# Three rotating PSUM banks for an expert's gate and up products, the down products two steps behind

### Which function is being tuned?

```python
x = x + tanh(g_xattn[0]) * L0_xattn(layernorm(x), ctx_2048, ...)
x = x + tanh(g_ffn[0])   * L0_ffn(layernorm(x), router_w, w_gate, w_up, w_down)
...
def L0_ffn(x, router_w, w_gate, w_up, w_down):        # E, K, I = 32, 8, 96
    probs = softmax(x @ router_w.T)
    rw, sel = top_k(probs, K);  rw = rw / sum(rw)
    for e in range(E):
        w_e = sum(where(sel == e, rw, 0))
        acc += (silu(x @ w_gate[e]) * (x @ w_up[e])) @ w_down[e] * w_e
```

### Which lines change?

The three products' banks rotate: the k-th of the products gate(0), up(0), gate(1), up(1), ... goes to bank k modulo 3. So gate(n) takes the bank of up(n-2) and waits for hw(n-2); up(n) takes the bank of gate(n-1) and waits for gated(n-1). The down products of a step are issued two steps later instead of one, and ScalarE's cast to h_hi and GpSimd's subtraction for h_lo one step later. The chain from tanh to hw is computed in place in one tile h of three buffers, and h_hi and h_lo have three buffers. The high parts of the next gate and up weights wait for the up products instead of the down products. The tail and the addition of a block's result move one step back. In attention the statistics of the tokens go from pair 1 to 4, their normalisation from pair 3 to 6.

```diff
-STATS_AT, NORM_AT = 1, 3
+STATS_AT, NORM_AT = 4, 6
-START = [PASS * (b // 2 + 1) + 1 + (12 if b < B - 2 else 5) * (b % 2) for b in range(B)]
+START = [PASS * (b // 2 + 1) + 2 + (12 if b < B - 2 else 5) * (b % 2) for b in range(B)]
-    GATE, UP, ACCS, SPARE = (0, 1), 2, 3, (5, 6, 7)
+    PAIR, ACCS, SPARE = (0, 1, 2), 3, (5, 6, 7)
+    def gate_bank(n):
+        return bank(PAIR[2 * n % 3])
+    def up_bank(n):
+        return bank(PAIR[(2 * n + 1) % 3])
 # TensorE
                     if n >= 2:
-                        pe.wait_ge(gated, n - 1)
-                    split_products(bank(GATE[n % 2]), x_products(n, 0), check=True).then_inc(gate_ready, 1)
+                        pe.wait_ge(hw_done, n - 1)
+                    split_products(gate_bank(n), x_products(n, 0), check=True).then_inc(gate_ready, 1)
...
                     if n:
-                        pe.wait_ge(hw_done, n)
-                    split_products(bank(UP), x_products(n, 1), check=True).then_inc(up_ready, 1)
+                        pe.wait_ge(gated, n)
+                    split_products(up_bank(n), x_products(n, 1), check=True).then_inc(up_ready, 1)
...
-                    if 1 <= n <= NST:
-                        down(n - 1)
+                    if 2 <= n < NST + 2:
+                        down(n - 2)
 # ScalarE
+                def high_part(n):
+                    act.wait_ge(hw_done, n + 1)
+                    if n >= 3:
+                        act.wait_ge(down_done, n - 2)
+                    act.copy(h_hi[n % 3][:, :], h[:, n % 3, :]).then_inc(hhi_done, 1)
...
                     if G >= 2:
-                        act.wait_ge(down_done, GT * (G - 1))
+                        act.wait_ge(*((up_ready, GT * (G - 1)) if i < 2 else (down_done, GT * (G - 1))))
...
-                        act.activation(sg[:, n % 2, :], bank(GATE[n % 2]), ACT.Tanh, scale=0.5).then_inc(tanh_done, 1)
-                        act.wait_ge(hw_done, n + 1)
-                        act.copy(h_hi[n % 2][:, :], hw[:, n % 2, :]).then_inc(hhi_done, 1)
+                        act.activation(h[:, n % 3, :], gate_bank(n), ACT.Tanh, scale=0.5).then_inc(tanh_done, 1)
+                    if 1 <= n <= NST:
+                        high_part(n - 1)
 # VectorE
-                        dve.scalar_tensor_tensor(gg[:, :], sg[:, n % 2, :], 1.0, bank(GATE[n % 2]), ALU.add, ALU.mult
-                                                 ).then_inc(gated, 1)
+                        part = h[:, n % 3, :]
+                        dve.scalar_tensor_tensor(part, part, 1.0, gate_bank(n), ALU.add, ALU.mult).then_inc(gated, 1)
...
-                        dve.tensor_tensor(hw[:, n % 2, :], gw[:, :], bank(UP), ALU.mult).then_inc(hw_done, 1)
+                        dve.tensor_tensor(part, part, up_bank(n), ALU.mult).then_inc(hw_done, 1)
...
-                    if n and n % PASS == 0 and n <= NST:
+                    if n >= PASS and n % PASS == 1 and n < NST + 2:
                         add_experts(n // PASS - 1)
 # GpSimd
+                    if 1 <= n <= NST:
+                        low_part(n - 1)
```

More of the change, by code:

```diff
@@ L1067, in experts_tail @@
         lo = [[m.sb(f"wlo_{n}{i}", [P, GW], F32R) for n in "gud"] for i in range(2)]
[L1068 to L1073, removed]
+        h = m.sb("h", [P, 3, BLK], F32)
+        h_hi = [m.sb(f"h_hi{i}", [P, BLK], F32R) for i in range(3)]
+        h_lo = [m.sb(f"h_lo{i}", [P, BLK], F32R) for i in range(3)]
         wabs = m.sb("wabs", [P, 2 * QUARTERS], F32)
@@ L1353, in down @@
                         r = slice(t * P, (t + 1) * P)
-                        mm = split_products(ps[:, c:c + D], [(h_hi[n % 2][:, r], hi[G % 2][2][:, d]),
-                                                             (h_hi[n % 2][:, r], lo[G % 2][2][:, d]),
-                                                             (h_lo[n % 2][:, r], hi[G % 2][2][:, d])],
+                        mm = split_products(ps[:, c:c + D], [(h_hi[n % 3][:, r], hi[G % 2][2][:, d]),
+                                                             (h_hi[n % 3][:, r], lo[G % 2][2][:, d]),
+                                                             (h_lo[n % 3][:, r], hi[G % 2][2][:, d])],
                                             first=(s == 0 and t % 2 == 0), last=(s == PASS - 1))
@@ L1562, in _ @@
                         act.wait_ge(gate_ready, n + 1)
-                        if n >= 2:
-                            act.wait_ge(gated, n - 1)
-                        act.activation(sg[:, n % 2, :], bank(GATE[n % 2]), ACT.Tanh, scale=0.5).then_inc(tanh_done, 1)
-                        act.wait_ge(hw_done, n + 1)
-                        if n >= 2:
-                            act.wait_ge(down_done, n - 1)
-                        act.copy(h_hi[n % 2][:, :], hw[:, n % 2, :]).then_inc(hhi_done, 1)
+                        if n >= 3:
+                            act.wait_ge(h_ready, n - 2)
+                        act.activation(h[:, n % 3, :], gate_bank(n), ACT.Tanh, scale=0.5).then_inc(tanh_done, 1)
+                    if 1 <= n <= NST:
+                        high_part(n - 1)
+                    if n < NST:
                         if n // GT + 1 < NG:
@@ L1777, in _ @@
                         dve.wait_ge(tanh_done, n + 1)
-                        dve.scalar_tensor_tensor(gg[:, :], sg[:, n % 2, :], 1.0, bank(GATE[n % 2]), ALU.add, ALU.mult
-                                                 ).then_inc(gated, 1)
+                        part = h[:, n % 3, :]
+                        dve.scalar_tensor_tensor(part, part, 1.0, gate_bank(n), ALU.add, ALU.mult).then_inc(gated, 1)
                         dve.wait_ge(gated, n + 1)
                         dve.wait_ge(wb_in[n % 3], 32 * (n // 3 + 1))
-                        dve.tensor_tensor(gw[:, :], gg[:, :], wb[n % 3][:, :], ALU.mult).then_inc(weighed, 1)
+                        dve.tensor_tensor(part, part, wb[n % 3][:, :], ALU.mult).then_inc(weighed, 1)
                         dve.wait_ge(weighed, n + 1)
                         dve.wait_ge(up_ready, n + 1)
-                        if n >= 2:
-                            dve.wait_ge(h_ready, n - 1)
-                        dve.tensor_tensor(hw[:, n % 2, :], gw[:, :], bank(UP), ALU.mult).then_inc(hw_done, 1)
+                        dve.tensor_tensor(part, part, up_bank(n), ALU.mult).then_inc(hw_done, 1)
                     for what in SIDE[n]:
                         side(what)
-                    if n and n % PASS == 0 and n <= NST:
+                    if n >= PASS and n % PASS == 1 and n < NST + 2:
                         add_experts(n // PASS - 1)
@@ L1802, in inverse_root, with low_part @@
                     pool.tensor_tensor(o, v, half_pow[:, 0:n].unsqueeze(2), ALU.pow).then_inc(*done[0])
+                def low_part(n):
+                    pool.wait_ge(hhi_done, n + 1)
+                    if n >= 3:
+                        pool.wait_ge(down_done, n - 2)
+                    pool.tensor_tensor(h_lo[n % 3][:, :], h[:, n % 3, :], h_hi[n % 3][:, :].bitcast(F32), ALU.subtract
+                                       ).then_inc(h_ready, 1)
                 def split_low(G, i):
```

### What did one profiled run look like?

The page is one execution under the profiler, slowest core; times in us unless marked ns, Lnnn a source line. Parts: engine busy times, 40 slices in busy tenths (PEclk is TensorE's granted clock), DMA queues, the critical chain, the costliest instruction groups (busy, mean ns, idle before and its releaser), DMA issues. The chain is left out here.

```text
span 1604.2 us, 27309 instructions
## 1 busy us (share of the span) xinstructions
PE 1386.9 (86%) x10102; PEld 998.8 (62%) x10109; DVE 1127.1 (70%) x1963; ACT 869.7 (54%) x1292; POOL 512.6 (32%) x482
## 2 busy tenths in 40 slices
PE   6999999999999999999993688899888888888653
PEld 4766666666666666666542577677767666767532
DVE  5467776777776867778783468767586868686766
ACT  2466766666665666756772243443545454545435
POOL 2111121221211212102111356665555555555200
PEclk8999999999999999999996699999999999999975
DMA  5875928649378385682841654544333333433000
GB/s 128 174 143 102 129 93 147 120 102 134 100 116 131 107 131 117 100 142 89 128 66 49 213 145 111 138 108 107 109 83 112 90 111 96 116 91 109 7 7 14
DMA packets 175858, 173.06 MB, mean 108 GB/s; under 512 B 94469, under 2 KB 142798, under 8 KB 175726
## 3 DMA queue, kind: packets, MB, share of 16 engines
q1 hardware_dynamic: 173982, 166.93, 48.5%
q0 software_dynamic: 1536, 4.33, 0.9%
q10 hardware_dynamic: 208, 0.05, 0.0%
HBM read 136.37 MB, written 34.88 MB: 107 GB/s over the span
## 5 line engine op out<-in xcount | busy, mean ns | idle before, releaser
L771 ACT ACTIVATE probs<-ps 128x1024 f32<-128x1024 f32 (+1 forms) x416 | 402.9, 1030 | 74.9 <-PE ps L689 73.5
L919 DVE TENSOR_SCALAR probs<-probs,pmax 128x1024 f32<-128x1024 f32 (+1 forms) x416 | 329.3, 819 | 59.9 <-ACT probs L771 56.4
L703 PE MATMUL ps<-probs,vaug 128*32 128x256 f32 (+1 forms) x3328 | 226.7, 387 | 7.8 <-DVE probs L919 6.2
L1569 ACT CAST h_hi<-hw 128x512 fp32r<-128x512 f32 x96 | 59.6, 620 | 315.0 <-DVE hw L1787 306.2
L1845 POOL TENSOR_TENSOR h_lo<-hw,h_hi 128x512 fp32r<-128x512 f32 x96 | 133.2, 1387 | 264.9 <-ACT h_hi L1569 264.9
L1004 POOL TENSOR_TENSOR phisum<-phisum,phi 128x256 f32<-128x256 f32 x96 | 72.6, 756 | 435.0 <-DVE phi L890 435.0
L689 PE MATMUL ps<-qstk,kstk 48*128 48x256 f32 (+1 forms) x1664 | 162.2, 308 | 7.0 <-ACT probs L771 4.2
L689 PEld LDWEIGHTS ps<-qstk,kstk 48*128 48x128 f32 (+1 forms) x1664 | 112.4, 182 | 80.4 <-issue 59.8
L567 PE MATMUL ps<-wvk_hi,ctxT 128*128 128x512 f32 (+1 forms) x416 | 159.0, 423 | 2.4 <-DVE ctxT L869 1.9
L1778 DVE SCALAR_TENSOR_TENSOR gg<-sg,ps 128x512 f32<-128x512 f32 x96 | 65.2, 679 | 130.9 <-ACT sg L1565 130.9
L1318 PE MATMUL ps<-whi_d,h_hi 128*128 128x256 f32 x384 | 115.4, 301 | 27.0 <-POOL h_lo L1845 21.6
(11 more groups left out here) (250 smaller groups left out, 2938.8 us busy)
## 6 DMA issues: line engine op xcount, KB each, us to landing
kstk<-kparts SPq DMA_DIRECT2D x90, 384.0 KB, 13.8
kparts<-kpart SPq DMA_DIRECT2D x96, 256.0 KB, 2.6
ctx<-ctx SPq DMA_DIRECT2D x27, 512.0 KB, 4.5
raw_g<-L_ffn_w_gate SPq DMA_DIRECT2D x64, 192.0 KB, 2.9
raw_u<-L_ffn_w_up SPq DMA_DIRECT2D x64, 192.0 KB, 3.1
raw_d<-L_ffn_w_down SPq DMA_DIRECT2D x32, 384.0 KB, 3.4
wb<-wsel SPq DMA_DIRECT2D x64, 192.0 KB, 3.4
wb<-wsel SPq DMA_DIRECT2D x64, 128.0 KB, 3.0
```

What stands on the lines that cost most here:

```text
L703: mm = pe.matmul(ps[32 * j:32 * j + 32, ACC * BANK + g * S:ACC * BANK + (g + 1) * S], vaug[odd][0:n, t, h * VW:h * VW + 32], probs[0:n, u ...
L771: act.activation(probs[0:n, u % PROBS, :], ps[0:n, c:c + 2 * BANK], ACT.Exp).then_inc(exp_done, 1)
L919: dve.tensor_scalar(probs[0:n, u % PROBS, :], probs[0:n, u % PROBS, :], PROB_MIN, pmax[odd][0:n, t:t + 1], ALU.max, ALU.min).then_inc(clip ...
L1569: act.copy(h_hi[n % 2][:, :], hw[:, n % 2, :]).then_inc(hhi_done, 1)
```

### How fast was the old version?

| | before |
|---|---|
| median of 3 runs | 1616.63 us (1614.82 to 1616.82) |
| profiled execution, its own time | 1605.98 us |
| its span | 1604.2 us |
| TensorE busy | 1386.9 us (86%) |
| VectorE busy | 1127.1 us (70%) |
| ScalarE busy | 869.7 us (54%) |
| GpSimd busy | 512.6 us (32%) |
| mean granted TensorE clock | 0.948 |

### What was predicted before the run?

The prediction took TensorE, the busiest engine once the expert steps run, as the limit. From 1616.6 us it took 46 for the experts' waits and 3 for attention, and added 3 for the tail: about 1571 us, range 1556 to 1596.

### Did it help?

Run time went down by 3.5%.

The changed kernel took 1556.93 us (median of 4 runs, 1551.36 to 1563.04) against 1616.72 us (4 runs): 59.8 us less. The ratio on record is 0.9652, with a 95% interval of 0.9622 to 0.9683; the quotient of the two medians is 0.963.

A forecast was written before the change was run, and what follows sets the result against it.

The forecast's parts named there:

- The 3 us for attention: Attention: with the token statistics at pair 4, VectorE's 24.0 us of idle waits for tokens go; counted as 3 us won.
- 42.2 + 18.6 = 60.8 us can be won: Expert steps: TensorE's waits for hw (42.2 us) and h_lo (18.6 us) go; three quarters, 46 us, counted as won.
- The work per step stays the same: Expert steps: the change leaves the work of each step as it was; no time of its own in the sum.
- gate(n) waits in place of up(n): Expert steps: where VectorE falls more than a step behind, the wait moves to gate; one reason for 46 of 60.8 us.
- The 5.3 us stay: Expert blocks: the first down product's 5.3 us wait for the addition of the last block remains; no gain counted.
- The tail's 3 us: Tail: it starts one step later and ends some 3 us later relative to the last products; 3 us added.
- The rival outcome: Expert steps: VectorE sets the pace, waits move to gate, 0.95 clock adds some 10 us; about 1627 us; slower given 0.04.

### Why the prediction came out on the right side, with three terms mis-sized

The forecast was 1571 us, 45.6 us under the time of before, and the kernel took 1556.9 us, 59.8 us under it. The main cause is made of two parts of like size. VectorE no longer stands at pair 1 of attention waiting for the tokens' DMA: that alone, with nothing else changed, took the time from 1611.1 to 1588.5 us, 22.6 us. And TensorE no longer waits for h_lo, and hardly for hw, in the expert steps, where these waits were 72.1 us in all, of which 3.5 us for hw are left: the change to the experts alone took the time to 1582.0 us, 29.1 us less.

**The 3 us for attention, because TensorE "waited only 6.2 us for the clipped probabilities": mis-sized, 22.6 us measured.** The step looked for the price of VectorE's 24.0 us stall in one wait of TensorE. VectorE's list is in order, so everything behind the stall was late too, and TensorE waited for another piece of it: 14.5 us in 7 waits for a copy of 0.15 us that frees a bank. In the three other traces with the statistics at pair 1 that wait was 15.7, 20.1 and 16.3 us, and it vanished when they moved. The gain measured is some microseconds above the wait; what makes the difference is not shown.

**"42.2 + 18.6 = 60.8 us can be won", of which three quarters, 46 us, for the experts' waits for hw and h_lo: right in kind, too large; 29.1 us measured.** The waits named were the right ones, but not separate prices. With the rotating banks alone the kernel gained nothing (1614.2 us against 1611.1): TensorE went past up and then waited 60.8 us for h_lo instead of 21.6. With the down products, casts and subtractions moved later and the banks left as they were, it gained 15.2 us. Given that lag, the banks added 13.8 us. One late producer, hw, stood behind both waits, and the banks paid only where down no longer waited for it as well.

**"The work per step stays the same": this failed, and it ate most of the rest.** The instructions stayed the same, their durations didn't. The cast and the subtraction for h_lo moved one step later, and GpSimd's subtraction now ran into VectorE's multiplication by the tokens' weights: in 42 of the 96 steps the multiplication began while the subtraction was under way, in 30 of them about 0.17 us after its start (in the kernel before it was 4, all in the subtraction's last 0.2 us). That multiplication went from 893 to 1249 ns on average, and VectorE's busy time in the experts' stretch from 432.8 to 485.4 us, while it was already what TensorE waited for. When GpSimd was made to wait until the multiplication was done, nothing else changed, the multiplication took 905 ns and the kernel 1541.7 us: 15.2 us faster than the change as made, or 10.9 us if each is counted from the kernel before of its own comparison (1612.4 and 1616.7 us). So 29.1 us is what was left of some 40 to 44 us, near the 46 us of the forecast, if the two differences are added (this sum was not run with the statistics put back).

**Where VectorE falls more than a step behind, "gate(n) waits in place of up(n)": half right.** gate waited only 3.5 us for hw. It was up that waited, 19.3 us, now for VectorE's gated, an operation earlier than hw, and the side products for VectorE's at, 14.2 us. With VectorE's multiplication cut to 64 of its 512 columns (the rest goes unweighted) the kernel took 1540.0 us, 16.9 us less, and the waits for gated fell to 10.5 us.

**"The 5.3 us stay", of the wait for the addition of a block's result: they became 10.5 us.** The profile books the longer wait as "issue", in 2 waits that end 0.1 us after the addition does. Ahead of the two additions VectorE's scaling of yn took 3.04 and 2.04 us instead of 0.62 beside GpSimd's subtractions; with GpSimd's subtraction for h_lo made to wait, it took 0.61 us again and the two waits for the addition made 6.3 us.

**The tail's 3 us: held.** It took 106.4 us after the last down product. In the three traces with down one step behind it took 102.1 to 104.1 us, in the five with two steps 106.0 to 106.6 us.

**The rival outcome did not come: 1627 us, with VectorE setting the pace, all waits moved to gate and TensorE at 0.95 of its clock throughout.** The mean granted clock in the experts' stretch did go down, from 0.97 to 0.95 of full speed (a mean over time at 2.4 GHz and at the lower level, 1.2 GHz), but TensorE's busy time there fell, 525.1 to 515.5 us, and the waits that should have moved whole came back in part only.

### What carries over to other kernels?

A wait in a trace has a producer behind it: before two waits are added up as a gain, see whether they hang on the same late result, because removing one then only moves TensorE to the next. Where a wait has no producer's name, as "issue" here, look in the timeline for what ended just before it does. When an engine with an ordered list stalls on a load it could take later, look for everybody who waits for any later item of that list, small copies that free banks above all. And when work is moved by a step between VectorE and GpSimd, look at what now runs at the same time: one added wait that kept two instructions apart was worth 11 to 15 us here.

### What did the runs show of the hardware?

A VectorE multiplication of two SBUF tensors that starts while GpSimd subtracts two SBUF tensors does not finish before the other does. Alone it took 0.69 us for 512 columns. In the experts' stretch of the changed kernel 65 such starts fell inside a GpSimd subtraction (42 inside one for h_lo, 23 inside one for a weight's low part), and each time the multiplication ended 543 to 606 ns behind it. Between 920 and 1460 us 53 of the 89 multiplications overlapped an h_lo; the median of all 89 was 1.59 us, and the longest, beside the subtraction for a weight's low part, took 2.29 us. In the kernel with the added wait one of the 96 overlapped an h_lo. With 64 columns it took 0.22 us alone and 1.21 us beside an h_lo of 1.30 us, ending 0.08 us behind it.

The profile books this as busy time of VectorE, not as a wait, so no list of waits shows it; only the mean or the spread of one instruction does. VectorE's next product, which reads one tensor from SBUF and the other from PSUM, took 686 to 690 ns in every one of its executions in that stretch of the changed kernel. It did so in the kernel with the added wait too, where 83 of its 96 executions ran beside an h_lo. A single SBUF tensor does not always keep an instruction clear: the scaling of yn has one, and took 0.34 to 0.35 us alone and 1.23 to 1.89 us in the six executions of the changed kernel that began inside a GpSimd subtraction, ending 0.15 us behind it.

The Trainium skill, SBUF — State Buffer, section "Who interferes with whom", says that a VectorE instruction with two SBUF inputs contends with a GpSimd instruction that reads SBUF, and that one with a single SBUF input, outside the two-port modes, doesn't; by that rule the traces agree on both counts. The same page, section "Summary: rules for kernel authors", has the second to issue fully blocked until the first is done. The 64 columns that took 1.21 us agree; the 512 columns nearly do, as they ended 543 to 606 ns behind the subtraction and need 691 ns alone.
